# First graph stage: degrees and maxima on VectorE, counts on TensorE; more staging in the wide layers

## The chip, the cores and the metric

The kernel runs on one core of a Trainium2 chip. The metric is the device time of one execution in microseconds. Below, TensorE (PE) multiplies matrices, VectorE (DVE) works elementwise, ScalarE (ACT) applies functions, GpSimd (Pool) does the rest, and SyncE (SP) issues transfers.

## The reference

Four layers, each a graph step and a feed-forward step with a residual, on 1354 nodes of 256 features and one adjacency matrix with positive weights. Cut to the first two layers and the kind of the last:

```python
# graph step 0
rowsum = adj.sum(axis=1)
d = where(rowsum > 0, rowsum ** -0.5, 0.0)
x = x + relu((d[:, None] * adj * d[None, :]) @ ln(x) @ W + b)
# feed-forward 0: 8 experts of 512 hidden, two chosen per node
gates = top2(softmax(ln(x) @ Wg))
x = x + sum_e gates[:, e] * (gelu(ln(x) @ W1[e] + b1[e]) @ W2[e] + b2[e])
# graph step 1
head = (adj > 0) / max(sqrt(sum((adj > 0) ** 2, axis=-1)), 1e-12)
inc = adj + head
x = x + (inc @ ln(x)) / sum(inc, axis=-1)
# feed-forward 1: 8 experts of 1024 hidden, two chosen, and two shared ones
# feed-forward 3: 8 experts of 1024 hidden, two chosen
```

Layer 2 (attention over graph, then a state-space block) and graph step 3 are not touched by the change, but for the maximum of adj over one axis, which a later stage uses.

## The kernel before

Each engine has a program written out by hand, and semaphores tie the five together; every engine works strictly in its order, and so does each queue. The nodes lie in NT = 11 tiles of 128 rows, the last with 74. A tile of the transposed adjacency, `adj3[:, j, :]`, is 128 x 1354 in float32, and all 11 stay in SBUF (tile name adjT).

**First graph stage.** DVE makes the layer norm in two groups of tiles, 8 and 3 (`ln_stats`, `ln_apply`, lines 1363 to 1378; `own` lets DVE wait for its own last result). PE transposes (691) and multiplies by W (860) into two PSUM banks psY, and DVE copies each product to V (1677). Between these copies DVE runs `count_tile(j)` for tiles 0 to 6: `cnt` gathers how many entries are positive (1670), `mxp` the maximum (1671), both 128 x 1354 partial results per partition. Pool adds all tiles into `row` (579), PE sums `row` over partitions to the degrees (875), DVE forms `dinv` with a square root on ACT, scales V by it (1692), and PE runs the sum adj times V in `attend` (848), tile by tile in two banks. `take0(t)` on DVE (1701, 1703) takes each, adds the residual, and tiles 7 to 10 are counted there. Then Pool reduces `cnt` and `mxp` over partitions (584, 585). `head_norms`, in six pieces inside f0, turns the counts into reciprocal roots (1731, 1732), and `block1` builds adj + head for graph step 1. The transposes and the gate logits (708) of the next stage follow the layer norm.

**Routed blocks.** f0, f1 and f3 sort the nodes by expert into 18 blocks of one or two units (11 pairs, 7 singles). A block loads its expert's weights in pieces of 512 KB: in f0 one for each layer, in the wide f1 and f3 two each. A piece lands in a staging buffer, ACT or Pool makes its high half (`block_weights_hi`, 1069; `last_weights`, Pool, 614), DVE its low half (`weights_lo`, 1408), and that frees the buffer. `BUFFERS` gives how many there are, `ORDER` that the first-layer pieces of block k+1 are loaded ahead of the second-layer pieces of block k. A block also loads biases into one of `B_SLOTS` = 4 slots, free again after the output of block k-4; SP's order puts that wait ahead of the pieces. On PE a block runs the first layer (754) and, behind the first layer of the following block where the order says so, the second (770). On ACT `blocks` takes for each hidden pair p bias and gelu (1130) and the high half of the result (`hidden_hi`, 1106), and converts the second-layer pieces at the block's end. On DVE a block runs `weights_lo` and `block_input_lo` for the next block, `hidden_lo` (1542) for every p, `weights_lo` for its own second layer, and `output` of the block before (1553).

## Time and profile before

| | us |
|---|---|
| median of 3 runs (1770.51 to 1775.99) | 1773.66 |
| the profiled execution | 1766.2 |
| its span | 1764.4 |
| busy PE / DVE / ACT / POOL | 1363.0 / 1293.2 / 760.8 / 579.7 |

The span is the time between the first and the last instruction of the traced execution; busy times are shares of it on each engine and overlap. Rows of the trace below carry a start in us from the beginning of the span. A wait is idle time of an engine with the instruction that ended it.

### The profile page before, as it was taken

How to read it: one execution, taken by the hardware profiler on the slowest of the kernel's cores; microseconds unless marked ns; L12 is line 12 of the kernel's file. 1: busy time of each engine (PE TensorE's matmuls, PEld its weight loads, DVE VectorE, ACT ScalarE, POOL GpSimd, SP SyncE). 2: the span in 40 equal slices, each digit the busy share in tenths (PEclk: the TensorE clock that was granted, in tenths of full speed). 3: DMA queues.
4: the chain of work that ended last, by engine and by line, in shares of the span. 5: the costliest groups of instructions: out<-in, count | busy, mean ns of one | idle time of the engine just before them, and what ended most of it. 6: DMA issues, size and time to landing. Idle time of an engine off the chain costs nothing.

```text
span 1764.4 us, 21640 instructions
## 1 busy us (share of the span) xinstructions
PE 1363.0 (77%) x7944; PEld 978.7 (55%) x7944; DVE 1293.2 (73%) x1891; ACT 760.8 (43%) x1355; POOL 579.7 (33%) x348
## 2 busy tenths in 40 slices
PE   2692677398889899888947878798797999388983
PEld 2582565285778775566413333233556777367873
DVE  7656588867488885667579999999555556668785
ACT  1001567005377785222494545545251112167772
POOL 8003444000167650000005666656100000046762
PEclk7695799698899999899957999999899999589997
DMA  6002576302268873101000000000220000357884
GB/s 224 1 25 78 165 228 194 104 25 63 79 222 266 262 246 103 54 1 39 0 0 0 0 1 0 0 1 0 89 109 19 0 1 1 105 179 261 255 259 162
DMA packets 70726, 168.49 MB, mean 95 GB/s; under 512 B 16226, under 2 KB 37852, under 8 KB 70108
## 3 DMA queue, kind: packets, MB, share of 16 engines
q1 hardware_dynamic: 60716, 132.24, 23.5%
q0 software_dynamic: 9904, 34.87, 5.6%
q8 instruction: 63, 1.03, 0.2%
q14 instruction: 43, 0.35, 0.1%
HBM read 149.96 MB, written 17.12 MB: 95 GB/s over the span
## 4 chain that ended last, share of the span: by engine, by line
PE 34%; DVE 33%; DMA 11%; issue 9%; ACT 9%; POOL 2%; SPq 1%; DVEq 0%; ACTq 0%; POOLq 0%
PE psY L848 13%; DVE work L1883 11%; PE psY L812 4%; PE psH L797 4%; DMA stage<-in_w 4%; PE psY L860 3%; DMA xT<-in_w 3%; PE psY L770 3%; ACT xn L1130 2%; DVE wparts L1408 2%; PE psH L754 2%; DVE work L1878 2%; DMA adjT<-in_w 2%; DVE x L1582 2%; DVE xn L1378 1%
## 5 line engine op out<-in xcount | busy, mean ns | idle before, releaser
L661 POOL TENSOR_TENSOR work<-work,wparts 128x904 f32<-128x904 f32 x96 | 201.6, 2101 | 237.3 <-DVE work L1883 232.8
L770 PE MATMUL psY<-wparts,work 128*128 128x256 f16 x1740 | 211.3, 283 | 51.0 <-DVE wparts L1408 48.8
L754 PE MATMUL psH<-V,wparts 128*128 128x256 f16 (+1 forms) x2160 | 207.3, 255 | 25.4 <-DVE wparts L1408 16.0
L770 PEld LDWEIGHTS psY<-wparts,work 128*128 128x128 f16 x1740 | 174.0, 101 | 83.0 <-DVE wparts L1408 57.4
L982 PE MATMUL psH<-work,ident 128*128 128x452 f32 x384 | 176.6, 589 | 45.2 <-POOL work L661 31.1
L1883 DVE TENSOR_TENSOR_SCAN work<-psM,carry,work 128x452 f32<-128x452 f32 x192 | 206.3, 1134 | 0.0
L754 PEld LDWEIGHTS psH<-V,wparts 128*128 128x128 f16 x2160 | 178.7, 98 | 49.5 <-DVE wparts L1408 18.9
L1290 ACT ACTIVATE psM<-adjT,mA 128x452 f32<-128x452 f32 x192 | 123.1, 642 | 152.9 <-DVE work L1883 152.9
L595 POOL DMA_INDIRECT V<-xd_f,gi x32 | 40.9, 1277 | 339.3 <-DVEq L1527 330.7
L982 PEld LDWEIGHTS psH<-work,ident 128*128 128x128 f32 x384 | 69.2, 198 | 149.8 <-issue 72.5
L1542 DVE SCALAR_TENSOR_TENSOR work<-xn,work 128x512 f16<-128x512 f32 (+1 forms) x180 | 115.3, 671 | 45.6 <-ACT work L1106 45.4
L1408 DVE SCALAR_TENSOR_TENSOR wparts<-stage,wparts 128x1024 f16<-128x1024 f32 x102 | 127.7, 1257 | 24.4 <-ACT wparts L1069 18.1
L614 POOL TENSOR_SCALAR wparts<-stage 128x1024 f16<-128x1024 f32 x34 | 98.6, 2900 | 112.6 <-DMA stage<-in_w 101.5
L1130 ACT ACTIVATE xn<-psH,b 128x256 f32<-128x256 f32 (+1 forms) x360 | 133.0, 456 | 1.7 <-PE psH L754 1.6
L848 PE MATMUL psY<-xn,work 128*128 128x257 f32 (+3 forms) x484 | 108.5, 387 | 30.4 <-DVE xn L1378 28.9
L848 PE MATMUL psY<-V,adjT 128*128 128x256 f32 (+6 forms) x484 | 109.3, 389 | 12.0 <-DVE xT L1971 6.9
L848 PEld LDWEIGHTS psY<-xn,work 128*128 128x128 f32 (+3 forms) x484 | 91.5, 190 | 47.1 <-issue 29.1
L848 PEld LDWEIGHTS psY<-V,adjT 128*128 128x128 f32 (+3 forms) x484 | 92.0, 191 | 29.0 <-DVE xT L1971 7.7
L812 PE MATMUL psY<-wparts,work 128*128 128x256 f16 (+1 forms) x792 | 94.4, 281 | 17.4 <-DVE x L1625 17.3
L1069 ACT ACTIVATE wparts<-stage 128x1024 f16<-128x1024 f32 x68 | 73.4, 1087 | 71.8 <-DMA stage<-in_w 61.1
L1038 ACT ACTIVATE std<-var 128x8 f32<-128x8 f32 (+1 forms) x20 | 4.3, 214 | 219.5 <-DVE var L1368 219.5
L1106 ACT ACTIVATE work<-xn 128x512 f16<-128x512 f32 (+1 forms) x180 | 97.7, 590 | 0.0
(293 smaller groups left out, 2384.1 us busy)
## 6 DMA issues: line engine op xcount, KB each, us to landing
stage<-in_w SPq DMA_DIRECT2D x102, 512.0 KB, 4.1
xT<-in_w SPq DMA_DIRECT2D x36, 512.0 KB, 7.1
adjT<-in_w SPq DMA_DIRECT2D x36, 512.0 KB, 6.8
wparts<-in_w SPq DMA_DIRECT2D x18, 512.0 KB, 6.0
adjT<-in_adj SPq DMA_DIRECT2D x11, 677.0 KB, 16.5
adjT<-in_adj POOLq DMA_DIRECT2D x1, 7447.0 KB, 21.8
tmp<-in_b SPq DMA_DIRECT2D x30, 128.0 KB, 4.9
b<-in_b SPq DMA_DIRECT2D x28, 128.0 KB
```

Source lines behind the costliest of these rows:

```text
L614: nc.gpsimd.tensor_scalar(wp[fb][:, W_SLOT[stage_, k], 1, 0, PIECE:2 * PIECE], staged(stage_, b), WS, None, ALU.mult)\
L661: nc.gpsimd.tensor_tensor(hC[k % 2][:, b, :], hS[k % 2][:, b, :], Cs[k % 4].rearrange("p (o n) -> p o n", o=1).broadcast_to([P, 2, MW]), A ...
L754: last = nc.tensor.matmul(psH[i % H_BANKS][:, f % 2 * w:(f % 2 + 1) * w], wp[fb][:, ws, 0, wq, (kk * fb + f) * P:(kk * fb + f + 1) * P], x ...
L770: last = nc.tensor.matmul(psY[y % Y_BANKS][:, 0:D], hB[fb][s][hq][:, f, h * P:(h + 1) * P], wp[fb][:, ws, 1, wq, f * D:(f + 1) * D], start ...
L812: last = nc.tensor.matmul(psY[(y0 + i) % Y_BANKS][0:rows(t), 0:D], hT[fb][(s * NC + c + half) % 2][hq][:, f, n_ * P:n_ * P + rows(t)], wp[ ...
L848: last = nc.tensor.matmul(psY[y % Y_BANKS][0:rows(t), 0:cols], src(j)[0:rows(j), t * P - off:t * P - off + rows(t)], values[0:rows(j), j, ...
L982: last = nc.tensor.matmul(psH[d][:, 0:MW], ident[:, :], hC[k % 2][:, d, :], start=(n == 0), stop=(n == DS - 1))
L1130: last = nc.scalar.activation(hraw[:, g % 4, f % 2 * w:(f % 2 + 1) * w], psH[i % H_BANKS][:, f % 2 * w:(f % 2 + 1) * w], func, bias=b1[:, ...
L1290: nc.scalar.activation(psA[s % 2][:, 0:MW], delta[:, d, c * MW:(c + 1) * MW], ACT.Exp, scale=mA3[:, n, d:d + 1])\
L1408: stt(lo, staged(stage_, STAGED[q][0]), WS, hi, ALU.mult, ALU.subtract).then_inc(w_split, 1)
L1542: stt(lo, hraw[:, g % 4, 0:2 * UW[k] * P].rearrange("p (f n) -> p f n", f=2), HS, hi, ALU.mult, ALU.subtract).then_inc(h_split, 1)
L1883: nc.vector.tensor_tensor_scan(hS[k % 2][:, d, :], psA[s % 2][:, 0:MW], dBx[k % 2][:, d, :], carry[:, n * DB + d:n * DB + d + 1], ALU.mult ...
```

## The change

It does three things. In the first graph stage, DVE adds the tiles for the degrees and takes the maxima as they land, right behind the layer norm. ACT copies the projected tiles to V and scales the tiles 6 to 10 of it; DVE scales 0 to 5. The counting follows the degrees, two tiles ahead and then one in each `take0`. The sum of the counts over partitions is made by three matmuls with a broadcast weight of ones (a new stage "cnt"), which stand between the last two tiles of `attend`, and ACT takes their roots on the way to `row`. One reduction over partitions is left on Pool, for the maxima, into `work`; ACT copies its result to V and later to `row`. `block1` multiplies by the root instead of dividing, since a factor for each row cancels in the ratio.

```diff
-            for j in range(1, NT):
-                pool.wait_ge(adj_in[j], DMA)
-                if j > 1:
-                    pool.wait_ge(tile_sum, j - 1)
-                nc.gpsimd.tensor_tensor(row[:, 0:N], adj3[:, 0, :] if j == 1 else row[:, 0:N], adj3[:, j, :], ALU.add)\
...
-            pool.wait_ge(part_done, 1)
+            pool.wait_ge(tile_max, 1)
+            pool.wait_ge(v_ready, 2)
+            pool.partition_all_reduce(mx_all, mxp, P, bass.bass_isa.ReduceOp.max).then_inc(all_done, 1)
...
             pool.wait_ge(y_used, Y_BANKS + Y0["f0"])
-            pool.partition_all_reduce(nB, cnt, P, bass.bass_isa.ReduceOp.add).then_inc(all_done, 1)
-            pool.partition_all_reduce(row[:, 0:N], mxp, P, bass.bass_isa.ReduceOp.max).then_inc(all_done, 1)
```

On PE and ACT:

```diff
-            pe.wait_ge(tile_sum, NT - 1)
+            pe.wait_ge(tile_sum, 1)
...
-            pe.wait_ge(v_ready, 1)
-            attend(y, range(NT), lambda j: adj3[:, j, :], 0, V3, D)
+            y = attend(y, range(NT - 1), lambda j: adj3[:, j, :], 0, V3, D, v_ready)
+            pe.wait_ge(part_done, 1)
+            i = H0["cnt"]
+            for c in range(NC):
+                pe.wait_ge(h_used, i + 1)
+                nc.tensor.matmul(psH[i % H_BANKS][:, 0:CHUNK_W[c]], ones[:, 0:1].broadcast_to([P, P]),
+                                 cnt[:, c * CW:c * CW + CHUNK_W[c]], start=True, stop=True).then_inc(h_done, 1)
+                i += 1
+            attend(y, (NT - 1,), lambda j: adj3[:, j, :], 0, V3, D)
```

```diff
+            for t in range(NT):
+                y = Y0["g0"] + t
+                act.wait_ge(y_done, y + 2)
+                nc.scalar.activation(V3[0:rows(t), t, 0:D], psY[y % Y_BANKS][0:rows(t), 0:D], ACT.Copy).then_inc(y_used, 1)
             act.wait_ge(deg_max, 1)
             nc.scalar.activation(dsq[:, :], dinv[:, :], ACT.Sqrt).then_inc(deg_root, 1)
+            act.wait_ge(dinv_set, 1)
+            act.wait_ge(y_used, Y_BANKS + Y0["g0"] + NT)
+            for t in range(J_GROUPS[1][0], NT):
+                r = rows(t)
+                if t == NT - 1:
+                    act.wait_ge(v_ready, 1)
+                last = nc.scalar.activation(V3[0:r, t, 0:D], V3[0:r, t, 0:D], ACT.Copy, scale=dinv[0:r, t:t + 1])
+            last.then_inc(v_ready, 1)
             ln_root("f0", (0,))
+            act.wait_ge(deg_done, 1)
+            for c in range(NC):
+                take(H0["cnt"] + c, nB[:, c * CW:c * CW + CHUNK_W[c]], CHUNK_W[c], ACT.Sqrt)
...
-            nc.scalar.activation(nB, nB, ACT.Sqrt).then_inc(cnt_root, 1)
+            act.wait_ge(y_done, Y0["g0"] + 2 * NT + 1)
+            nc.scalar.activation(mx, mx_all, ACT.Copy).then_inc(mx_kept, 1)
...
+            act.wait_ge(blk, 2 * NC)
+            nc.scalar.activation(row[:, 0:N], mx, ACT.Copy).then_inc(mx_back, 1)
```

On DVE (`wide` and `own` as before):

```diff
+                if j == 0:
+                    own(ts(cnt, adj3[:, 0, :], 0.0, None, ALU.is_gt))
+                else:
+                    own(stt(cnt, adj3[:, j, :], 0.0, cnt, ALU.is_gt, ALU.add))
+                if j == NT - 1:
+                    dve.sem_inc(part_done, 1)
...
+            for j in range(NT):
                 dve.wait_ge(adj_in[j], DMA)
-                if j == 0:
-                    ts(cnt, adj3[:, 0, :], 0.0, None, ALU.is_gt)
-                    own(nc.vector.tensor_copy(mxp, adj3[:, 0, :]))
-                else:
-                    stt(cnt, adj3[:, j, :], 0.0, cnt, ALU.is_gt, ALU.add)
+                if j == 1:
+                    own(tt(row[:, 0:N], adj3[:, 0, :], adj3[:, 1, :], ALU.add))
+                    own(tt(mxp, adj3[:, 0, :], adj3[:, 1, :], ALU.max))
+                elif j:
+                    own(tt(row[:, 0:N], row[:, 0:N], adj3[:, j, :], ALU.add))
+                    if j == NT - 1:
+                        dve.sem_inc(tile_sum, 1)
...
-            EARLY = 7
-            for t in range(NT):
-                y = Y0["g0"] + t
-                dve.wait_ge(y_done, y + 2)
-                nc.vector.tensor_copy(V3[0:rows(t), t, 0:D], psY[y % Y_BANKS][0:rows(t), 0:D]).then_inc(y_used, 1)
-                if t < EARLY:
-                    count_tile(t)
+            dve.sem_inc(tile_max, 1)
...
+            dve.sem_inc(dinv_set, 1)
...
-            for i, r in ((slice(0, NT - 1), P), (slice(NT - 1, NT), LAST)):
-                v = V3[0:r, i, 0:D]
-                last = tt(v, v, dinv[0:r, i].unsqueeze(2).broadcast_to([r, i.stop - i.start, D]), ALU.mult)
-            own(last)
-            dve.sem_inc(v_ready, 1)
...
+            n = J_GROUPS[0][1]
+            tt(V3[:, 0:n, 0:D], V3[:, 0:n, 0:D], dinv[:, 0:n].unsqueeze(2).broadcast_to([P, n, D]), ALU.mult).then_inc(v_ready, 1)
+            count_tile(0)
+            count_tile(1)
...
-                if t < NT - EARLY:
-                    count_tile(EARLY + t)
-                    if t == NT - EARLY - 1:
-                        dve.sem_inc(part_done, 1)
+                if t + 2 < NT:
+                    count_tile(t + 2)
```

```diff
-            def head_norms(i):
...
-                    dve.wait_ge(all_done, 2)
-                    dve.wait_ge(cnt_root, 1)
-                own(ts(n, n, 1e-12, None, ALU.max))
-                own(nc.vector.reciprocal(n, n))
+            def head_norms():
...
+                dve.wait_ge(h_used, H_BANKS + H0["cnt"] + NC)
+                own(ts(nB, nB, 1.0, None, ALU.max))
             def block1(dst, av, w, c, n):
-                own(stt(dst, av, 0.0, wide(nB[:, c * CW:c * CW + w], n, w), ALU.is_gt, ALU.mult))
-                return tt(dst, dst, av, ALU.add)
+                own(tt(dst, av, wide(nB[:, c * CW:c * CW + w], n, w), ALU.mult))
+                return stt(dst, av, 0.0, dst, ALU.is_gt, ALU.add)
...
-                if 3 <= k < 9:
-                    head_norms(k - 3)
+                if k == 3:
+                    head_norms()
+                    dve.wait_ge(mx_kept, 1)
...
+                if t == GROUPS[0][-1]:
+                    dve.wait_ge(mx_back, 1)
```

Second, f1 has 6 staging buffers instead of 4, f3 8:

```diff
-BUFFERS = {"f0": 4, "da": 2, "f1": 4, "dz": 2, "f2": 2, "f3": 4}
+BUFFERS = {"f0": 4, "da": 2, "f1": 6, "dz": 2, "f2": 2, "f3": 8}
...
+        wide_stage = {"f0": [wflat[:, 8 * PIECE:12 * PIECE].bitcast(F32)], "f1": [xT[:, 0:2 * PIECE], work[:, 6144:6144 + 2 * PIECE]],
+                      "f3": [adjT[:, 2 * i * PIECE:2 * (i + 1) * PIECE] for i in range(3)]}
...
+                    if at == 4 and stage_ == "f1":
+                        sp.wait_ge(y_done, Y0["da"] + NT + 1)
```

Third, the order in a routed block: ACT converts the first of a block's own second-layer pieces behind the gelu of pair p = `firsts`, ahead of the last one or more `hidden_hi`; waits of ACT move to where they are needed; DVE converts its low half in the middle of the `hidden_lo`.

```diff
+                    if p == 0 and k >= 2:
+                        act.wait_ge(y_done, Y0[stage_] + U0[k - 1] + 1)
+                    elif p == 0 and stage_ == "f1":
+                        act.wait_ge(y_done, Y0["da"] + CHUNK_T[1][-1] + 2)
...
-                    act.wait_ge(b_in[b], 2 * DMA * loads)
...
-                    if k >= 2:
-                        act.wait_ge(y_done, Y0[stage_] + U0[k - 1] + 1)
-                    elif stage_ == "f1":
-                        act.wait_ge(y_done, Y0["da"] + CHUNK_T[1][-1] + 2)
...
+                    act.wait_ge(b_in[b], 2 * DMA * loads)
...
+                        if p == firsts:
+                            block_weights_hi(stage_, k, firsts)
                     hidden_hi(k, pairs - 1)
-                    block_weights_hi(stage_, k, firsts)
...
+                        if p == half - 1:
+                            weights_lo(stage_, k, half)
                     for i in range(half, n):
-                        weights_lo(stage_, k, i)
+                        if i > half:
+                            weights_lo(stage_, k, i)
```

What stands on Pool in the first graph stage, before, from the last of the ten adds on (ISA without operands sets up a library, ISA with operands at 584 and 585 is the reduction over partitions):

```order
L579 TENSOR_TENSOR row<-row,adjT 128x1354 [waits tile_sum,adj_in9]
L579 TENSOR_TENSOR row<-row,adjT 128x1354 [waits tile_sum,adj_in10]
L584 ISA
L584 ISA V<-work 128x1354 [waits y_used,part_done]
L585 ISA row<-work 128x1354
L587 DMA gw<-in_g2n 128x512
L588 DMA bias<-in_bias 128x256
```

And after:

```order
L586 ISA
L586 ISA work<-work 128x1354 [waits v_ready,tile_max]
L589 DMA gw<-in_g2n 128x512 [waits y_used]
L590 DMA bias<-in_bias 128x256
L597 DMA work<-xd_f,gi 128x256 [waits all_done,h_done,xd_out,idx_set]
```

The adds are gone, one reduction is left, and its waits are for the maxima and the scaled V.

DVE from the end of the layer norm on, before:

```order
L1661 MEMSET deg 128x11 [waits ln_out]
L1677 COPY V<-psY 128x256 [waits y_done,chain]
L1667 TENSOR_SCALAR work<-adjT 128x1354 [waits adj_in0]
L1668 COPY work<-adjT 128x1354
L1677 COPY V<-psY 128x256 [waits y_done,chain]
L1670 SCALAR_TENSOR_TENSOR work<-adjT,work 128x1354 [waits adj_in1]
L1671 TENSOR_TENSOR work<-work,adjT 128x1354
```

And after:

```order
L1695 MEMSET deg 128x11 [waits ln_out]
L1710 TENSOR_TENSOR row<-adjT 128x1354 [waits adj_in1,adj_in0,chain]
L1711 TENSOR_TENSOR work<-adjT 128x1354 [waits chain]
L1713 TENSOR_TENSOR row<-row,adjT 128x1354 [waits adj_in2,chain]
L1716 TENSOR_TENSOR work<-work,adjT 128x1354 [waits chain]
```

Copies and counts have left this place; sums and maxima take turns, tile by tile, and wait for tiles alone.

DVE in a routed block of f1, before (1542 is `hidden_lo`, 1408 `weights_lo`, 1553 `output`):

```order
L1532 SCALAR_TENSOR_TENSOR V<-psM,V 128x256 [waits xb_hi]
L1542 SCALAR_TENSOR_TENSOR work<-xn,work 128x512 [waits h_hi] x4
L1408 SCALAR_TENSOR_TENSOR wparts<-stage,wparts 128x1024 [waits w_hi_act]
L1553 SCALAR_TENSOR_TENSOR V<-psY,b 128x256 [waits y_done,z_out1,b_in0]
L1408 SCALAR_TENSOR_TENSOR wparts<-stage,wparts 128x1024 [waits w_hi_pool]
L1553 SCALAR_TENSOR_TENSOR xT<-psY,b 128x256 [waits y_done,z_out2,b_in0]
```

And after (1573, 1439, 1584 are the same helpers):

```order
L1563 SCALAR_TENSOR_TENSOR V<-psM,V 128x256 [waits xb_hi]
L1573 SCALAR_TENSOR_TENSOR work<-xn,work 128x512 [waits h_hi] x2
L1439 SCALAR_TENSOR_TENSOR wparts<-stage,wparts 128x1024 [waits w_hi_act]
L1573 SCALAR_TENSOR_TENSOR work<-xn,work 128x512 [waits h_hi] x2
L1584 SCALAR_TENSOR_TENSOR V<-psY,b 128x256 [waits y_done,z_out1,b_in1]
L1439 SCALAR_TENSOR_TENSOR wparts<-stage,wparts 128x1024 [waits w_hi_pool]
```

The conversion that waits for w_hi_act, the first piece of the second layer, stands between the two halves of the hidden rows.

## Rows read from the trace of the kernel before

**Rows 1.** Timeline, first graph stage: start, busy us, engine line op out<-in xcount.
```profile
17.15 29.83 POOL L579 TENSOR_TENSOR row<-row,adjT 128x1354 f32<-128x1354 f32 x9
...
18.43 7.80 DVE L1378 TENSOR_SCALAR xn<-x,mv,rstd 128x256 f32<-128x256 f32 x3
...
36.26 3.95 DVE L1670 SCALAR_TENSOR_TENSOR work<-adjT,work 128x1354 f32<-128x1354 f32 x1
...
57.22 2.07 PE L860 MATMUL psY<-gw,xT 128*128 128x256 f32 x4 [1.34 <-DVE V L1677]
58.56 1.56 DVE L1671 TENSOR_TENSOR work<-work,adjT 128x1354 f32<-128x1354 f32 x1
60.16 0.42 DVE L1677 COPY V<-psY 128x256 f32<-128x256 f32 x1
...
67.62 2.73 PE L875 MATMUL psM<-ones,row 128*128 128x1 f32 x22
...
71.57 3.16 DVE L1692 TENSOR_TENSOR V<-V,dinv 128x2560 f32<-128x2560 f32 x2
```

**Rows 2.** Timeline over a longer stretch, the attention sum of that stage.
```profile
74.84 54.34 PE L848 MATMUL psY<-V,adjT 128*128 128x256 f32 x242 [4.49 <-DVEq L1694]
```

**Rows 3.** Timeline of the end of the first graph stage.
```profile
130.01 8.11 POOL L584 PARTITION_ALL_REDUCE V<-work  x1 [83.03 <-DVE tmp L1701]
...
131.72 4.42 DVE L1368 TENSOR_SCALAR var<-mv 128x3 f32<-128x3 f32 x1
...
136.63 5.87 DVE L1378 TENSOR_SCALAR xn<-x,mv,rstd 128x256 f32<-128x256 f32 x3
138.03 4.33 POOL L585 PARTITION_ALL_REDUCE row<-work  x1
...
144.68 6.14 PE L708 MATMUL psM<-wgate,xT 128*128 128x8 f32 x28 [0.58 <-ACT xT L1042]
```

**Rows 4.** Timeline of the same steps ahead of the first wide stage.
```profile
396.98 0.17 DVE L1368 TENSOR_SCALAR var<-mv 128x3 f32<-128x3 f32 x1
...
399.59 1.06 DVE L1378 TENSOR_SCALAR V<-x,mv,rstd 128x256 f32<-128x256 f32 x3
```

**Rows 5.** Chain that ended last: start us, us, engine, tile, line, count.
```profile
1366.63 4.54 PE psH L1005 x12
```

**Rows 6.** Timeline of Pool, the first gather of the first mixture stage.
```profile
173.76 1.98 POOL L595 DMA_INDIRECT work<-xd_f,gi  x1 [30.24 <-DVEq L1527]
```

**Rows 7.** Waits in f1, 482 to 665: us in total, times, longest us.
```profile
ACT wparts L1069 <- DMA xT<-in_w: 36.9, 27, 3.5
...
PE psY L770 <- DVE wparts L1408: 17.1, 8, 3.9
...
POOL wparts L614 <- issue: 8.5, 1, 8.5
```

**Rows 8.** Timeline inside f1, one routed block.
```profile
565.18 0.42 DVE L1553 SCALAR_TENSOR_TENSOR V<-psY,b 128x256 f32<-128x256 f32 x1
...
567.44 0.93 SPq L487 DMA_DIRECT2D xT<-in_w  x2
...
572.42 1.23 DVE L1408 SCALAR_TENSOR_TENSOR wparts<-stage,wparts 128x1024 f16<-128x1024 f32 x1
...
573.90 1.21 DVE L1408 SCALAR_TENSOR_TENSOR wparts<-stage,wparts 128x1024 f16<-128x1024 f32 x1
574.41 1.06 ACT L1069 ACTIVATE wparts<-xT 128x1024 f16<-128x1024 f32 x1 [2.02 <-DMA xT<-in_w]
...
575.17 5.42 PE L770 MATMUL psY<-wparts,work 128*128 128x256 f16 x48 [2.54 <-DVE wparts L1408]
```

**Rows 9.** Waits in f3, 1538 to 1740.
```profile
PE psY L770 <- DVE wparts L1408: 17.6, 10, 3.9
```

**Rows 10.** Page, part 6, DMA issues: KB each, median us to landing.
```profile
xT<-in_w SPq DMA_DIRECT2D x36, 512.0 KB, 7.1
```

**Rows 11.** Groups of instructions by line: busy, mean ns | idle before.
```profile
L1732 DVE RECIPROCAL V<-V 128x226 f32<-128x226 f32 (+1 forms) x6 | 9.4, 1565 | 0.2
```

More of the change, by code:

```diff
@@ L76 @@
     ("g0", T_ITEMS, 2 * NT),
+    ("cnt", NC, 0),
     ("t_f0", T_ITEMS, 0),
@@ L114 @@
 W_HI = []
-_loads, _held, _his = [0] * 4, [None] * 4, {"act": 0, "pool": 0}
+_loads, _held, _his = [0] * 8, [None] * 8, {"act": 0, "pool": 0}
 ORDER = {}
@@ L285, in build @@
               4: wflat[:, 0:8 * PIECE].rearrange("p (s w q n) -> p s w q n", s=2, w=2, q=2)}
-        wide_stage = {"f0": wflat[:, 8 * PIECE:12 * PIECE].bitcast(F32), "f1": xT[:, 0:2 * PIECE],
-                      "f3": adjT[:, 0:2 * PIECE]}
+        wide_stage = {"f0": [wflat[:, 8 * PIECE:12 * PIECE].bitcast(F32)], "f1": [xT[:, 0:2 * PIECE], work[:, 6144:6144 + 2 * PIECE]],
+                      "f3": [adjT[:, 2 * i * PIECE:2 * (i + 1) * PIECE] for i in range(3)]}
         def staged(stage_, b):
-            return stage[:, b, :] if b < 2 else wide_stage[stage_][:, (b - 2) * PIECE:(b - 1) * PIECE]
+            return stage[:, b, :] if b < 2 else wide_stage[stage_][b // 2 - 1][:, b % 2 * PIECE:(b % 2 + 1) * PIECE]
         hraw = xn[:, :, :].rearrange("p t n -> p (t n)")[:, 0:4 * CW].rearrange("p (r n) -> p r n", r=4)
@@ L294, in build @@
         mxp = work[:, 4096 + N:4096 + 2 * N]
+        mx_all = work[:, 8192:8192 + N]
+        mx = V[:, 0:N]
         cmp = [V[:, N + 704 * i:N + 704 * (i + 1)] for i in range(2)]
-        nB = V[:, 0:N]
+        nB = row[:, 0:N]
         iota_j = dsp[:, 0:P]
@@ L388, in build @@
         b_in = [sem(f"b_in{s}") for s in range(B_SLOTS)]
-        st_in = [sem(f"st_in{s}") for s in range(4)]
+        st_in = [sem(f"st_in{s}") for s in range(8)]
         w_hi = {"act": sem("w_hi_act"), "pool": sem("w_hi_pool")}
@@ L423, in build @@
         tile_sum = sem("tile_sum")
+        tile_max = sem("tile_max")
         part_done = sem("part_done")
         all_done = sem("all_done")
-        cnt_root = sem("cnt_root")
+        mx_kept = sem("mx_kept")
+        mx_back = sem("mx_back")
         deg_done = sem("deg_done")
@@ L429, in build @@
         deg_root = sem("deg_root")
+        dinv_set = sem("dinv_set")
         v_ready = sem("v_ready")
@@ L620, in blocks @@
                 if stage_ == "f0":
-                    pool.wait_ge(all_done, 2)
+                    pool.wait_ge(all_done, 1)
+                    pool.wait_ge(h_done, H0["cnt"] + NC)
                 gather(stage_, 0)
@@ L913, in _ @@
             y = project(Y0["g2"], uT3, g2k[:, 0], KD, D)
-            pe.wait_ge(v_ready, 2)
+            pe.wait_ge(v_ready, 3)
             for c in range(NC):
@@ L1206, in _ @@
             first_weights_hi("dz", 1)
+            act.wait_ge(w_split, Q["f1", NB - 1, PIECES["f1"] - 1] + 1)
             dense("dz", ACT.Gelu, lambda s, c: None)
```

4 lines of the change are left out of this document (removed).

## Prediction

> **What bounds the kernel now.** I read the timeline first, because the change rewrites one stage, and then the waits of the two wide mixture stages. In the first graph stage [rows 1] TensorE stands still for most of the time between 28 and 75 us: DVE copies each projected tile out of PSUM, counts and takes maxima between the copies, and Pool adds up the column sums until 46.98. The reader is to see two things. DVE is slow while Pool adds (7.80 us for three normalising operations, 3.95 for one of the tile operations), and quick once Pool is still (1.56). And the end of the stage is fixed by TensorE: its attention sum of 242 matmul rows lasts 54.34 us and cannot begin before the scaled projection is there, at 74.84 [rows 2]. Behind it comes a tail [rows 3], in which Pool's two reductions over partitions run beside the last layer norm. `var` takes 4.42 us there and the three normalising operations 5.87; the same two rows of the first wide stage, with Pool still, take 0.17 and 1.06 [rows 4]. In the wide stages f1 and f3 the matmuls of the second layer wait for DVE's converted weights, 17.1 us over 8 waits [rows 7] and 17.6 over 10 [rows 9].
>
> **First graph stage, up to the attention sum.** Removed are Pool's ten adds, the 11 copies on DVE (they go to ScalarE) and the counting from before the degrees. Added on DVE are ten adds. With Pool still, the three normalising operations from 18.43 on last 1.06 as in [rows 4], so group 1 of the layer norm ends at 19.5 instead of 26.2. Then come 20 tile operations, sum and maximum in turn, each 1.56 long and 1.60 from start to start (58.56 to 60.16 in [rows 1]); the last add is the 19th, so it ends at 19.6 + 19 x 1.60 = 50.0. They do not wait for data: Pool took the same tiles 3.31 us apart from 17.15 on without a gap in that row, and DVE asks for each of them later. The projection is hidden under this loop: 11 tiles of 2.07 (57.22 in [rows 1]) from about 22 on end near 45, ScalarE copying behind it (0.42 for such a copy on DVE). If that cover failed, attention would slide by the part beyond 56. Then 22 rows of degree matmuls: 2.73 in [rows 1], where TensorE had been at work just before; here it has idled some 5 us, and 28 small matmuls after an idle stretch took 6.14 [rows 3], 0.219 each, so 22 x 0.219 = 4.8. I take 4.8; the other end is 2.73. They end at 54.8. From the end of the degree matmuls to the scaling was 1.22 before (70.35 to 71.57) and stays. Scaling was 3.16 for eleven tiles; DVE now does six, 3.16 x 6/11 = 1.7, and ScalarE the other five beside it, by the copy row 5 x 0.42 = 2.1, needed only from the seventh matmul on. Attention begins at 54.8 + 1.2 + 1.7 + 0.1 = 57.8 instead of 74.84: **-17.0**, with ends -15 (that the loop starts 2 us later) and -19 (warm degree matmuls).
>
> **Beside and behind the sum.** Three matmuls with a broadcast weight now stand on TensorE between attention tiles 9 and 10, and wait for the count of the last tile. Products in full precision stand in the trace as two rows each, so these are six. The nearest row is twelve that bring out 512 columns in 4.54, six of them 2.27 [rows 5]. By the attention row, 54.34 / 242 = 0.225 for 256 columns, six of 512 take 2.7, and 5.4 at half the clock. I take +2.3 (2.3 to 5.4). The counting itself hides in the sum: one tile operation of 1.6 and two short ones for each 4.9 us of attention; nothing but these three matmuls and tile 10 is queued behind that wait. The single reduction over partitions starts near 58, where its rows of 8.11 and 4.33 [rows 3] slow DVE's first two counts. At the worst DVE is held to 66, takes tile 0 at 68.5 and TensorE, with two banks, loses 1 us: 0 (0 to +1). The gathers that need its result stand at 173.76 [rows 6].
>
> In the tail nothing runs on Pool any more: 4.42 - 0.17 + 5.87 - 1.06 = **-9.1**, since `var`, the normalising and the transposes behind them are one chain. First stage together: -17.0 + 2.3 - 9.1 = -23.8.
>
> A rule of the Trainium skill speaks against the reduction: its page GPSIMD Engine Reference, section 3.2 on cross-partition work, gives 247.7 us for a reduction along partitions at 128 x 2048. By length that is an estimate of 164 us for 1354 columns. The rows of 8.11 and 4.33 disagree with it by a factor of twenty or more, for this form of the instruction; the sum goes by the rows.
>
> **f0.** Six reciprocals (9.4 us in all, [rows 11]) go, and one of them at most lay on the chain. The converted second-layer weights stand in front of the last hidden half on DVE instead of behind it, which moves 0.7 us from one operand of the same matmuls to the other. I take -1 (-3 to +2).
>
> **The wide stages f1 and f3.** Two edits meet here. The order: [rows 8] shows one block. TensorE could start its second layer at 572.63 and does at 575.17, since DVE converts the two second-layer pieces (572.42 and 573.90) only when all hidden halves are done; the change puts the first of them in the middle of the block. That takes 1.23 us off this end of the block where the piece has landed, half of the 2.54. Eight waits in f1 at 1.2, two of them shorter than that, make -8. Ten in f3, three of them short, -9. The staging, 4 buffers to 6 and 8: the second-layer pieces no longer wait for DVE's conversions two blocks earlier, so they land before the middle of the block, which the order needs. The first-layer pieces gain little, since their bias slot holds them: output of an earlier block at 565.18, their issue at 567.44, 1.8 after its end, ScalarE at work on them at 574.41 after a wait of 2.02. I take nothing more for it than -1 in each stage. Of the 17.1 us, the wait behind Pool's 8.5 us of reloading [rows 7] stays. f1 -9 (0 to -17), f3 -10 (0 to -18).
>
> **Sum.** -23.8 - 1 - 9 - 10 = -43.8. The profiled execution took 1766.2 (span 1764.4 and 1.8 around it), so 1722.4 by it; the median shown lies 7.5 above that execution, so 1729.9 as a median. I forecast **1730**.
>
> **Rivals.** (a) *Only the first stage gains.* The bias slot holds each block's first pieces, and the wide stages run at the pace of that loop whatever the order inside: for it speaks ScalarE's wait for first-layer pieces, 36.9 us in 27 waits [rows 7]; against it, that the row at 575.17 names DVE. Then -24.8: 1749. (b) *The wide stages become bound by TensorE.* All of 17.1 and 17.6 goes, and some of the 7.1 us of landing [rows 10], for which the second-layer loads in front of the first-layer ones are to blame: -24.8 - 34.7 = -59.5, so 1714. The 8.5 us reload speaks against the whole. (c) *The landing slows the first loop.* DVE's slow rows before 47 are put down to Pool above; if the landing tiles were to blame for those up to 28, the three normalising operations and some four tile operations stay slow: 4 x (3.95 - 1.56) = +9.6, so 1740. (d) *Slower: a late second-layer piece now holds the middle of a block.* ScalarE and DVE work in order, and the conversion stands ahead of the last activations and hidden halves of the same block; before, a late piece held only what came behind them. A piece issued with the first-layer pieces at 568.4 would be wanted near 580, some 12 us later, against 7.1 of landing; each us beyond is paid in up to 36 blocks, 36 us, less the 19 not gained either. It decides from a landing of 12.8 us: 0.7 x 36 = 25 cancels the first stage. At 13 us it is +36 - 25 = +11, about 1785. The row at 7.1 speaks against it. (e) *The reduction over partitions is long*, by the rule above: ended near 222 instead of 66, it would hold the gathers of 173.76 by 48 us or more, -44 + 48 = +4 at the least, 1778.
>
> **How the numbers follow.** Forecast 0.51; (a) 0.22; (b) 0.17; (c) 0.05; (d) 0.04, half of it about even and half slower; (e) 0.01. The range takes in (a), (b) and (c) with about 3 us for the median of few runs: 1711 to 1753. A measurement of this kernel can tell about 0.3% from no change, 5 us. Faster by more 0.95, within it 0.02, slower 0.03.
>
> **What would show it.** Right: the attention sum begins near 58 and ends near 114.5, with three 512-column matmuls of about 2.3 us in it; DVE's tile operations are 1.6 apart from 20 on; `var` back to 0.2 us before the last transposes; waits of the second layer for DVE of some 8 us in each wide stage instead of 17. Wrong: tile operations still near 4 us after Pool has gone; degree matmuls that wait for the projection; a row of ScalarE waiting for second-layer pieces in the middle of blocks; the old waits under another name, the bias slot's above all.

## The result, and the profile after

The changed kernel takes 1717.28 us in the median of four runs (1714.32 to 1720.95), against 1772.09 for the kernel before (four runs, 1768.76 to 1775.99); the ratio of the two is 0.9691, with a 95% interval of 0.9659 to 0.9723. The change is faster by 55 us. The forecast was 1730, its range 1711 to 1753.

The profiled execution of the changed kernel has a span of 1717.8, 46.6 shorter than the one of before. The table cuts both spans, and those of the experiments that time the rest, at places that all of them have: the last gate logits of a stage, and the first addition that combines the two experts of a node. Each entry is the difference of two such starts or ends in the timeline.

| us | first stage, to the logits | f0 | step 1, to the logits | f1 with the shared experts | layer 2 and step 3 | f3 |
|---|---|---|---|---|---|---|
| before | 150.8 | 172.7 | 86.0 | 290.4 | 815.8 | 234.1 |
| before, second trace | 151.0 | 170.7 | 85.4 | 292.6 | 818.0 | 235.0 |
| after | 127.6 | 169.4 | 85.5 | 281.9 | 818.8 | 219.9 |
| first stage only | 127.5 | 170.0 | 86.1 | 294.1 | 818.2 | 237.2 |
| staging only | 153.9 | 173.4 | 86.3 | 280.9 | 815.3 | 222.8 |
| order only | 150.0 | 173.4 | 85.4 | 292.0 | 813.8 | 233.8 |
| staging and order | 150.1 | 172.6 | 85.9 | 278.2 | 814.3 | 219.2 |
| after, five bias slots | 126.9 | 147.3 | 85.5 | 273.0 | 818.0 | 213.5 |
| before, five bias slots | 154.2 | 150.6 | 85.8 | 290.2 | 815.6 | 240.1 |

The first stage of the kernel before appears at two lengths, near 151 and near 154, in kernels that do not change it; the last section shows where the 3 us lie. Each row is a single trace, and these scatter: in the five rows with the old staging, f1 lies between 290.2 and 294.1 and f3 between 233.8 and 240.1. From before to after the first stage gives 23.2, f0 3.3, f1 8.5 and f3 14.2, and layer 2 with step 3 takes 3.0 back.

The first stage in the timeline of the changed kernel (start us, busy us, engine line, operation), to be held against [rows 1]:

```profile
18.51 1.06 DVE L1409 TENSOR_SCALAR xn<-x,mv,rstd 128x256 f32<-128x256 f32 x3
...
19.74 1.57 DVE L1710 TENSOR_TENSOR row<-adjT 128x1354 f32<-128x1354 f32 x1
...
21.74 11.99 PE L863 MATMUL psY<-gw,xT 128*128 128x256 f32 x44 [0.58 <-ACT xT L1053]
...
48.62 1.57 DVE L1713 TENSOR_TENSOR row<-row,adjT 128x1354 f32<-128x1354 f32 x1
...
50.39 4.65 PE L878 MATMUL psM<-ones,row 128*128 128x1 f32 x22 [16.66 <-DVEq L1715]
...
56.37 1.76 DVE L1731 TENSOR_TENSOR V<-V,dinv 128x1536 f32<-128x1536 f32 x1
...
58.91 4.19 POOL L586 PARTITION_ALL_REDUCE work<-work  x1 [50.52 <-ACT V L1198]
```

The normalising operations take 1.06 instead of 7.80, and VectorE's additions and maxima 1.57 from the first one on. The last addition starts at 48.62, the degree matmuls take the longer of the two times that the forecast had (4.65, at a granted clock of 0.50), the scaling of six tiles takes 1.76, and the reduction of the maxima runs at 58.91 beside the attention sum. That sum, the count matmuls within it, its last tile and the gate logits, from the chain that ended last (start us, us, what):

```profile
58.27 50.51 PE psY L851 x220
108.78 2.27 PE psH L887 x6
111.06 4.76 PE psY L851 x22
121.63 5.98 PE psM L711 x28
```

[Rows 2] began at 74.84, this sum at 58.27; three products take 2.27 between its tiles. In the tail, `var` and the normalising operations, against [rows 3]:

```profile
118.36 0.17 DVE L1399 TENSOR_SCALAR var<-mv 128x3 f32<-128x3 f32 x1
...
119.01 1.06 DVE L1409 TENSOR_SCALAR xn<-x,mv,rstd 128x256 f32<-128x256 f32 x3
```

In the wide stages TensorE's waits for second-layer weights, 17.1 and 17.6 us in [rows 7] and [rows 9], are these in f1 (us in total, times, longest):

```profile
PE psY L773 <- DVE wparts L1439: 9.6, 6, 4.8
```

and in f3:

```profile
PE psY L773 <- DVE wparts L1439: 5.8, 4, 2.5
```

### The profile page after: what moved, and what is told of

Its sections match the earlier page's. It is cut to its first block, busy times and chain, and to the rows that moved or that the text cites. A ratio compares the mean times of both kernels' runs of the same rounds, so it can differ in the third digit from the quotient of the medians.

```text
span 1717.8 us, 21633 instructions
## 1 busy us (share of the span) xinstructions
PE 1357.0 (79%) x7950; PEld 978.5 (57%) x7950; DVE 1261.6 (73%) x1877; ACT 768.4 (45%) x1374; POOL 546.2 (32%) x337
## 3 DMA queue, kind: packets, MB, share of 16 engines
q1 hardware_dynamic: 60716, 132.24, 23.2%
## 4 chain that ended last, share of the span: by engine, by line
PE 38%; DVE 35%; ACT 9%; issue 9%; DMA 8%; SPq 1%; POOL 1%; DVEq 0%; ACTq 0%; POOLq 0%
PE psY L851 12%; DVE work L1919 11%; PE psH L800 4%; PE psY L773 4%; PE psY L815 4%; PE psH L757 4%; PE psY L863 3%; DVE wparts L1439 3%; DMA stage<-in_w 3%; ACT xn L1141 2%; DVE work L1914 2%; DVE x L1616 2%; ACT wparts L1080 1%; DVE work L1573 1%; PE psH L936 1%
## 5 line engine op out<-in xcount | busy, mean ns | idle before, releaser
L664 POOL TENSOR_TENSOR work<-work,wparts 128x904 f32<-128x904 f32 x96 | 201.8, 2102 | 237.2 <-DVE work L1919 232.5
L773 PE MATMUL psY<-wparts,work 128*128 128x256 f16 x1740 | 203.2, 276 | 25.6 <-DVE wparts L1439 19.8
L773 PEld LDWEIGHTS psY<-wparts,work 128*128 128x128 f16 x1740 | 170.0, 99 | 52.7 <-DVE wparts L1439 29.4
L851 PE MATMUL psY<-V,adjT 128*128 128x256 f32 (+6 forms) x484 | 112.9, 397 | 11.0 <-DVE xT L2007 7.8
L1439 DVE SCALAR_TENSOR_TENSOR wparts<-stage,wparts 128x1024 f16<-128x1024 f32 x72 | 89.3, 1251 | 19.8 <-ACT wparts L1080 19.3
L815 PEld LDWEIGHTS psY<-wparts,work 128*128 128x128 f16 (+1 forms) x792 | 80.3, 103 | 31.9 <-DVE x L1659 19.9
L1914 DVE TENSOR_TENSOR work<-wparts,psY 128x1808 f32<-128x1808 f32 x48 | 96.5, 2011 | 1.1 <-PE psY L973 0.9
L1080 ACT ACTIVATE wparts<-stage 128x1024 f16<-128x1024 f32 x59 | 62.4, 1072 | 75.7 <-DMA stage<-in_w 64.1
```

The costliest lines, as they stand in the source:

```text
L664: nc.gpsimd.tensor_tensor(hC[k % 2][:, b, :], hS[k % 2][:, b, :], Cs[k % 4].rearrange("p (o n) -> p o n", o=1).broadcast_to([P, 2, MW]), A ...
L773: last = nc.tensor.matmul(psY[y % Y_BANKS][:, 0:D], hB[fb][s][hq][:, f, h * P:(h + 1) * P], wp[fb][:, ws, 1, wq, f * D:(f + 1) * D], start ...
L815: last = nc.tensor.matmul(psY[(y0 + i) % Y_BANKS][0:rows(t), 0:D], hT[fb][(s * NC + c + half) % 2][hq][:, f, n_ * P:n_ * P + rows(t)], wp[ ...
L851: last = nc.tensor.matmul(psY[y % Y_BANKS][0:rows(t), 0:cols], src(j)[0:rows(j), t * P - off:t * P - off + rows(t)], values[0:rows(j), j, ...
L1439: stt(lo, staged(stage_, STAGED[q][0]), WS, hi, ALU.mult, ALU.subtract).then_inc(w_split, 1)
L1914: tt(dBx[k % 2], u[:, :, c * MW:(c + 1) * MW], wide(psB[:, 0:MW], DB, MW), ALU.mult).then_inc(m_db, 1)
```

## The experiments

### The first stage alone

The first group of the change's edits on the kernel before; the staging and the routed blocks as they were.

```diff
-            pool.wait_ge(part_done, 1)
+            pool.wait_ge(tile_max, 1)
...
+                    own(tt(row[:, 0:N], row[:, 0:N], adj3[:, j, :], ALU.add))
```

> Only the rewrite of the first graph stage with its counts (and the shorter head_norms); staging and order of the routed blocks as before. Theory A (the forecast's sum, first stage -23.8 and f0 -1): 25 us faster than before, ratio about 0.986, and the wide stages as long as before (f1 from the end of the dense part to the end of its last second layer 185 us). Rival B (the medians moved 55 us, the profiled executions only 47, so the first stage is worth more than its trace shows): 30 us or more faster, ratio 0.983 or less.

Measured: median 1748.87, ratio 0.9860 (0.9839 to 0.9882), some 25 us. The table has the first stage at 127.5 and f0 2.7 shorter; the wide stages are not shorter but 3.7 and 3.1 longer in this one trace, about what single traces scatter. By the runs theory A holds.

### The staging alone

```diff
-BUFFERS = {"f0": 4, "da": 2, "f1": 4, "dz": 2, "f2": 2, "f3": 4}
+BUFFERS = {"f0": 4, "da": 2, "f1": 6, "dz": 2, "f2": 2, "f3": 8}
```

> Only the staging: f1 with 6 and f3 with 8 buffers, order and first stage as before. Theory A (the gain of the wide stages comes from the order, staging gives some -1 in each): ratio 0.998 to 1.000. Rival B (the staging is what counts, since loads start a block earlier and neither ScalarE nor Pool waits for them): 10 us or more faster, ratio 0.994 or less, with ScalarE's waits for first-layer pieces in f1 down from 36.9 us to below 15.

Measured: median 1746.61, ratio 0.9830 (0.9808 to 0.9852). Theory A falls; the staging alone is worth at least as much as the first stage. In the trace f1 is 9.5 and f3 11.3 shorter. TensorE's wait in f1 without any change of order:

```profile
PE psY L776 <- DVE wparts L1415: 9.9, 4, 5.7
```

ScalarE's waits for pieces there add up to 15.8 us (6.0, 5.4 and 4.4 by buffer), against 36.9 in [rows 7]; that is a little over the 15 that rival B gave. How it comes about is read from SP. Before, SP issued the second-layer pieces right ahead of the next block's first-layer pieces (this row, and 567.44 in [rows 8]):

```profile
563.38 2.25 SPq L487 DMA_DIRECT2D stage<-in_w  x2
```

With the staging it issues the first-layer pair first and the second-layer pair right behind it:

```profile
558.65 0.85 SPq L490 DMA_DIRECT2D work<-in_w  x2
559.61 1.15 SPq L490 DMA_DIRECT2D stage<-in_w  x2
```

and ScalarE is at work on the first of this pair 4.4 us after its issue, where it was 7.0 in [rows 8] (567.44 to 574.41):

```profile
563.06 1.06 ACT L1075 ACTIVATE wparts<-work 128x1024 f16<-128x1024 f32 x1 [1.74 <-DMA work<-in_w]
```

This pair is the quickest one of the stage. Over all blocks of f1 in which ScalarE waited for the first of the pair, the time from its issue is 7.0 us in the median before (13 blocks, 5.4 to 7.7) and 6.5 with the staging (9 blocks, 4.4 to 7.0). The larger part is that the pair goes out earlier: from its issue to the moment when ScalarE is free for it, it has 5.8 us in the median instead of 4.7.

### The order alone

```diff
+                        if p == firsts:
+                            block_weights_hi(stage_, k, firsts)
                     hidden_hi(k, pairs - 1)
-                    block_weights_hi(stage_, k, firsts)
...
+                        if p == half - 1:
+                            weights_lo(stage_, k, half)
```

> Only the order of the routed blocks on ScalarE and VectorE, with 4 staging buffers and the first stage as before. Theory A (order is what counts): 12 to 17 us faster, ratio 0.990 to 0.993, TensorE's waits for the second layer's weights in f1 near 9 us. Rival B (order without staging makes the second-layer piece late in the middle of a block): no gain or slower, ratio 0.999 to 1.01, with ScalarE waiting for stage pieces.

Measured: median 1767.24, ratio 0.9961 (0.9938 to 0.9983), between the two theories. The trace shows f1 and f3 where they were, and TensorE's wait in f1 only a little down:

```profile
PE psY L770 <- DVE wparts L1409: 13.9, 8, 3.1
```

So the order by itself is worth 3 to 11 us by the runs and about nothing in the one trace; it does not bring the 17 us that the forecast gave to it.

### Staging and order together

```diff
-BUFFERS = {"f0": 4, "da": 2, "f1": 4, "dz": 2, "f2": 2, "f3": 4}
+BUFFERS = {"f0": 4, "da": 2, "f1": 6, "dz": 2, "f2": 2, "f3": 8}
...
+                        if p == half - 1:
+                            weights_lo(stage_, k, half)
```

> Staging and order together, first stage as before. By the forecast -19 and some of f0, ratio about 0.989; if the two edits only add up, it is the sum of the two runs above; if they need each other, clearly more than that sum. If the 8 us by which the medians moved more than the profiled executions lie here, 27 us, ratio 0.985.

Measured: median 1737.84, ratio 0.9791 (0.9773 to 0.9809). The product of the two single ratios is 0.9792: they add up and do not need each other, and together they are worth more than either figure of the expectation. In the trace f1 is 2.7 and f3 3.6 shorter than with the staging alone, so behind the staging the order does show, if hardly above the scatter. With the first stage's 0.9860 the product would be 0.9654; the changed kernel has 0.9691, with an interval from 0.9659, so some us may be lost between the parts, but the runs do not show it.

### Five bias slots

The changed kernel with a fifth buffer for the biases of a block.

```diff
-B_SLOTS = 4
+B_SLOTS = 5
...
+        b2x = sb("b2x", [P, D])
```

> The changed kernel with five bias slots instead of four, so that the first-layer pieces of a block wait for the output of five blocks before. Theory A (after the change the bias slot is what holds the loads back, since SP issues them right behind an output): f3, whose 8 buffers leave room, is 4 to 8 us shorter, f1 with 6 buffers less; ratio to before 0.963 to 0.967. Rival B (TensorE and the order on VectorE bind the wide stages now): as the changed kernel, ratio 0.969, both stages within 2 us of 282 and 220.

Measured: median 1681.29, ratio 0.9506 (0.9484 to 0.9529), 36 us below the median of the changed kernel and well below the ratio that theory A gave. f3 is 6.4 shorter, as theory A said; f1 8.9, more than it said; and f0, which the expectation left out, 22.1. What SP waits for tells why. In f1 before, over the stretch of [rows 7] (us in total, times, longest), a row that the prediction should have had:

```profile
SPq L487 <- DVE wparts L1408: 116.2, 47, 10.3
```

All of SP's waiting in this stretch was for staging buffers. In the routed blocks of f1 after the change:

```profile
SPq L484 <- DVE V L1584: 35.1, 8, 5.4
SPq L484 <- DVE xT L1584: 28.7, 6, 5.3
SPq L494 <- DVE wparts L1439: 27.4, 21, 5.3
SPq L494 <- PE psY L815: 22.8, 1, 22.8
```

63.8 us of it are now for the output that frees a bias slot (line 484), and 27.4 for buffers; the 22.8 are one wait at the head of the stage, which the change adds because the two new buffers of f1 lie in space of `work` that the dense layer ahead uses. With five slots:

```profile
SPq L495 <- DVE wparts L1440: 105.5, 62, 17.0
```

it is for buffers again, but early enough: TensorE waits for second-layer weights once in f1, at its start.

```profile
PE psY L774 <- DVE wparts L1440: 5.3, 1, 5.3
```

### Five bias slots in the kernel before

```diff
-B_SLOTS = 4
+B_SLOTS = 5
```

> The kernel before with five bias slots and nothing else. Theory A (f0 is held by the bias slot alone, the wide stages by staging and bias slot together, so that each of the two limits has to be lifted for the other to show): f0 some 20 us shorter as in the changed kernel with five slots, f1 and f3 within 5 us of the kernel before (290 and 234); ratio 0.985 to 0.991. Rival B (the bias slot alone held all three): f1 and f3 shorter by 10 us or more each, ratio 0.975 or less.

Measured: median 1753.66, ratio 0.9886 (0.9853 to 0.9919). f0 is 22.1 shorter, f1 the same (290.2), f3 6.0 longer. Theory A holds but for that last 1 us: f0 was held by the bias slot, the wide stages by the staging first and by the bias slot only behind it. SP's waits say the same. In f0 before, 58.8 us of them were for outputs that free a bias slot and 23.3 for buffers; with five slots only the wait for buffers is left:

```profile
SPq L488 <- DVE wparts L1409: 63.1, 26, 9.3
```

In f3 after the change, with four slots, the bias slot has the larger share:

```profile
SPq L484 <- DVE work L1584: 72.2, 14, 8.6
SPq L494 <- DVE wparts L1439: 28.2, 15, 12.2
```

### Six buffers in f3

```diff
-BUFFERS = {"f0": 4, "da": 2, "f1": 6, "dz": 2, "f2": 2, "f3": 8}
+BUFFERS = {"f0": 4, "da": 2, "f1": 6, "dz": 2, "f2": 2, "f3": 6}
```

> The changed kernel with 6 staging buffers in f3 instead of 8. Theory A (with four bias slots a load is held by the bias slot before it is held by the seventh or eighth buffer): f3 takes as long as with 8, 220 us, ratio 0.969. Rival B (every buffer counts): f3 2 to 7 us longer, ratio 0.970 to 0.973.

Measured: median 1719.85, ratio 0.9713 (0.9690 to 0.9735), with f3 at 218.8 against 219.9 with eight. The ratio lies in rival B's range, but its interval overlaps that of the changed kernel, so the times do not decide. f3 in the trace is not longer, as theory A has it: with four bias slots no gain from the seventh and eighth buffer is seen.

### Pool's additions put back

```diff
+            for j in range(1, NT):
+                pool.wait_ge(adj_in[j], DMA)
...
+                nc.gpsimd.tensor_tensor(scr, adj3[:, 0, :], adj3[:, j, :], ALU.add).then_inc(scr_sum, 1)
             pool.wait_ge(tile_max, 1)
```

> The changed kernel with ten additions of adjacency tiles put back on Pool in the first stage, into a scratch area that nobody reads. Theory A (Pool's additions slow VectorE, whatever VectorE does): VectorE's tile operations take some 3.9 us instead of 1.57 until Pool is through near 47, the three normalising ones 7.8, and the attention sum begins near 78 instead of 58.3. Rival B (the landing tiles were what slowed VectorE): tile operations of 1.6, the sum near 58.

Its timeline:

```profile
14.27 35.10 POOL L592 TENSOR_TENSOR work<-adjT 128x1354 f32<-128x1354 f32 x10 [5.87 <-DMA adjT<-in_adj]
...
18.61 7.47 DVE L1418 TENSOR_SCALAR xn<-x,mv,rstd 128x256 f32<-128x256 f32 x3
...
26.25 3.83 DVE L1719 TENSOR_TENSOR row<-adjT 128x1354 f32<-128x1354 f32 x1
...
50.82 1.57 DVE L1722 TENSOR_TENSOR row<-row,adjT 128x1354 f32<-128x1354 f32 x1
...
79.73 4.58 PE L860 MATMUL psY<-V,adjT 128*128 128x256 f32 x10 [3.23 <-DVE V L1740]
```

Theory A: 7.47 for the three normalising operations, 3.83 and more for the tile operations until Pool is done at 49.37, 1.57 from there on, and the sum at 79.73, 21.5 later. The landing tiles have no part in it: in the changed kernel the operations take 1.06 and 1.57 while they land (DMA share 1.01 from 18 to 22 us, 1.02 from 22 to 26). So rival (c) of the prediction falls as well. One execution was timed, 1740.4.

### Reductions put back into the tail

```diff
             pool.wait_ge(y_used, Y_BANKS + Y0["f0"])
+            for i in range(2):
+                pool.partition_all_reduce(scr, mxp, P, bass.bass_isa.ReduceOp.max).then_inc(scr_sum, 1)
+                pool.wait_ge(scr_sum, i + 1)
```

> The changed kernel with two reductions over partitions put back on Pool behind the last attention tile, into a scratch area that nobody reads. Theory A (Pool's reductions slow the last layer norm on VectorE): the last var takes over 4 us again instead of 0.17, the three normalising operations over 5 instead of 1.06, and the gate logits end 8 to 10 us later than in the changed kernel (127.6). Rival B (something else held those rows): logits near 128.

```profile
116.17 8.71 POOL L592 PARTITION_ALL_REDUCE work<-work  x2 [52.93 <-DVE tmp L1745]
...
118.03 0.83 DVE L1404 TENSOR_SCALAR var<-mv 128x3 f32<-128x3 f32 x1
...
119.34 5.69 DVE L1414 TENSOR_SCALAR xn<-x,mv,rstd 128x256 f32<-128x256 f32 x3
```

The logits end at 133.4 instead of 127.6, 5.8 later and not 8 to 10; `var` takes 0.83 and not over 4, the normalising operations 5.69. One execution was timed, 1723.04. The mechanism of theory A holds, its size does not, and the rows say why: two reductions of maxima take 8.71 together, where the one of counts took 8.11 and that of maxima 4.33 [rows 3]. In both kernels VectorE gets through when Pool does: 125.03 against 124.88 here, 142.50 against 142.36 in [rows 3]. Read from these two cases, the price is how long Pool's reductions outlast the moment when VectorE could have been done, some 5 us of the 5.8 here (124.88 against 120.07 in the changed kernel).

### A wait that the change emptied

The change counts `v_ready` once more in the first stage and moves the waits of later stages from 2 to 3 in step 2, but not that of step 3, which stays at 3 and is now met long before. Its sum over V begins without the 0.64 us that it waited before:

```diff
-            pe.wait_ge(v_ready, 3)
+            pe.wait_ge(v_ready, 4)
             pe.wait_ge(adj_again, DMA)
```

> The changed kernel with one number more: TensorE's wait ahead of the sum over V in graph step 3 asks for v_ready 4 instead of 3 (the change counts v_ready once more in the first stage and leaves this wait as it was, so it no longer waits for the last copies of that stage). Theory A (the sum runs 0.6 us earlier without the wait, TensorE then idles 4.1 instead of 3.2 us, and its clock falls): the next sum's 88 rows take 19.4 us again instead of 21.9, with a granted clock of 1.00 at its start, and the span is 2 to 3 us shorter by that. Rival B (the longer row comes from something else in the changed kernel): still 21.9.

TensorE's timeline there (start us, busy us, then in brackets the idle time ahead and who ended it), before:

```profile
1381.45 9.84 PE L848 MATMUL psY<-V,adjT 128*128 128x258 f32 x44 [0.64 <-DVEq L1943]
1394.53 29.00 PE L848 MATMUL psY<-V,adjT 128*128 128x258 f32 x132 [3.23 <-DVE xT L1971]
```

after:

```profile
1345.50 9.78 PE L851 MATMUL psY<-V,adjT 128*128 128x258 f32 x44
1359.38 31.42 PE L851 MATMUL psY<-V,adjT 128*128 128x258 f32 x132 [4.11 <-DVE xT L2007]
```

with the wait put right:

```profile
1346.19 9.84 PE L851 MATMUL psY<-V,adjT 128*128 128x258 f32 x44 [0.64 <-DVEq L1979]
1359.27 29.00 PE L851 MATMUL psY<-V,adjT 128*128 128x258 f32 x132 [3.24 <-DVE xT L2007]
```

The second sum waits for VectorE in any case. Without the wait TensorE idles 4.11 in front of it, with it 3.24, and the sum is 2.4 us longer in the first case (31.42 against 29.00). The granted clock (the third number from the end of the row, in parts of full speed) in the first 3.6 us of it, after:

```profile
1359.40:1363.00 3.60, 3.60 (x9) 2.84 (x10) 0.33 (x1) 1.90 (x1) 0.00 (x0) 0.50 0.00 0
```

and with the wait put right:

```profile
1359.30:1363.00 3.70, 3.70 (x17) 3.26 (x18) 0.31 (x1) 1.88 (x1) 0.00 (x0) 1.00 0.00 0
```

Theory A holds. Layer 2 and step 3 take 815.3 instead of 818.8. The median is 1715.93, ratio 0.9683 (0.9656 to 0.9710), which the runs cannot tell from 0.9691.

### Both together

```diff
-B_SLOTS = 4
+B_SLOTS = 5
...
-            pe.wait_ge(v_ready, 3)
+            pe.wait_ge(v_ready, 4)
```

> The changed kernel with five bias slots and the wait for v_ready 4 ahead of the sum in graph step 3. If the two gains add up: 2.5 to 3.5 us below the kernel with five slots alone, that is 1678, ratio 0.948 to 0.950.

Measured: median 1681.45, ratio 0.9482 (0.9452 to 0.9513). That is no different from five slots alone, so the expected 2.5 to 3.5 us on top do not show; layer 2 and step 3 are 2.7 shorter in the trace, and f0, f1 and f3 together 2.4 longer. With five slots, with or without the wait, the kernel is 5% faster than the one before and some 2% faster than the changed one.

### The kernel before, once more

Nothing is changed.

> The kernel before, once more, for a second trace of it. The median of its runs lies 7.5 us and more above the execution whose trace the prediction used. Theory A (executions differ by what the weight loads of the wide stages meet): a trace of an execution nearer to the median has f1 and f3 together 5 us or more longer than 290.4 and 234.1, with the first stage the same to 1 us. Rival B (the difference lies in the first stage or spreads over all): f1 and f3 within 2 us.

One execution was timed, 1769.25, with a span of 1767.5. The 3.1 us over the first trace lie in f1 (+2.2), layer 2 and step 3 (+2.2) and f3 (+1.0), with f0 2.0 shorter. That is neither theory; what makes the median run of this kernel longer than its two traced ones stays open.

## Why the prediction was right, point by point

**The first stage** came out as its steps said. Group 1 of the layer norm ended at 19.6 (19.5 forecast), the last addition at 50.2 (50.0), the degree matmuls took 4.65 (4.8; TensorE had idled 16.66 us ahead of them, not some 5), the scaling 1.76 (1.7), and the sum began at 58.27 (57.8). It took 55.3 in its two parts instead of 54.34, at a granted clock of 0.50 in its first 4.7 us where before it was 0.65 in the first 5.2. Its three count products took 2.27, the tail gave 9.1 from the last attention tile to the last transposes (129.19 to 142.56 before, 115.82 to 120.12 after, 13.4 to 4.3). Together 23.2 against 23.8. That Pool was the cause in both places is shown by two runs, one of which puts 21.5 us back and the other 5.8. The Trainium skill, in SBUF — State Buffer, section Who interferes with whom and its terms, has VectorE and GpSimd share one pair of ports that one instruction holds to its end while the other blocks. The rows agree that the two get in each other's way: 3.83 is a 1.57 and some 2.3 of waiting. That the one waits for the other's end they do not show throughout: `var` of [rows 3] ends at 136.14, beside a reduction that runs on to 138.12. The reduction that is left takes 4.19. The rule of the Trainium skill that the prediction weighed (GPSIMD Engine Reference, section 3.2) would have made it an estimated 164 us; the measurement decides. The sum of rival (c) left out the 6.7 us of the normalising operations that its own condition keeps slow; the rival fell all the same.

**f0** gave 3.3 where -1 was taken, just outside the stated -3; the run with the first stage alone has 2.7 of it, so it is not the order of the blocks. One trace of before has f0 2.0 shorter than the other, so this is no more than about right.

**The wide stages** gave 8.5 and 14.2 where 9 and 10 were forecast, and this agreement is luck: it hides a wrong step. The prediction put -17 on the order and -2 on the staging. Alone, the order brings about nothing in the trace and 0.4% by the runs, and the staging 1.7%, 21 us in the trace (9.5 and 11.3 where -1 and -1 stood). The step that failed is the sentence that the first-layer pieces gain little because their bias slot holds them. It was read from one loop of [rows 8], where the issue at 567.44 follows an output by 1.8 us. But SP works in order: what held it was the second-layer pair in front, which waits for a buffer; 116.2 us of SP's waiting in f1 were for buffers, and none for a bias slot. More buffers let SP run up to the next bias slot. The order of the pairs in the queue is the same, but SP now stops ahead of a first-layer pair and not between the two, so that each burst begins with the first-layer pair, which goes out some 1 us earlier for ScalarE. Rival (b) named the second-layer loads in front of the first-layer ones, and had 0.17. Its own condition, that all of TensorE's waits go, did not come about: 9.6 and 5.8 us of them are left. One of these, 4.8 us at the start of f1, is the one behind Pool that the prediction kept. What the prediction calls reloading shows in the traces only as idle time of Pool that no releaser ends (8.5 us before, 10.9 after), behind two rows MODIFY_POOL_CONFIG (at 482.3 in the trace of before).

**The bias slot** of rival (a) was real, but one limit further on: it held f0 before, and after the change it holds all three stages, as the prediction's last sign of being wrong had it. The 36 us that a fifth slot brings on top were in no case of the prediction.

**The time.** By the traces the sum was 2.8 short (43.8 against 46.6). The other 9.9 of the 12.7 between 1730 and 1717.28 come from the last step, the 7.5 us added to go from the profiled execution to a median: the profiled execution of before is short for its kernel, whose runs here reach from 1763.36 to 1785.2, and that of after, 1719.7, lies 2.4 above its median. What was added as a constant is the scatter of one kernel; by the median alone rival (b)'s 1714 came nearer than the forecast. Some 3 us of that scatter may be the two lengths of the first stage, of which the trace used had the shorter. The 3.0 us that layer 2 and step 3 took back were not foreseen; 2.4 of them are the emptied wait.

## What to carry to other kernels

An in-order queue that issues loads is held by the first thing in it that waits: before pricing a deeper buffer, read that queue's own waits for the whole stage, and ask which limit is next, since lifting one of two limits shows only as far as the other. A reduction or an addition on Pool beside short VectorE work on the path slowed VectorE here by 5.8 and by 21.5 us, so it belongs beside long work of another engine, as the last reduction does here beside the attention sum. When a counter of a semaphore gains a step, every later wait on it has to be counted again; one that is left behind is met early, orders nothing any more, and shows only as a changed idle time.

## What the runs showed of the hardware

The same instructions of the first stage ran in two ways: of the six traces of kernels with the old first stage, four have the degree matmuls at 2.4 to 2.7 us and two at 4.52. In the trace of before its 22 rows of degree matmuls took 2.73 [rows 1] and the attention sum 54.34 [rows 2]; in the kernel with the staging alone, which does not touch them, they took 4.52 (timeline) and the sum 55.62 (chain), and the logits came 3.1 us later:

```profile
67.69 4.52 PE L881 MATMUL psM<-ones,row 128*128 128x1 f32 x22
```

```profile
76.69 55.62 PE psY L854 x242
```

The granted clock was 0.50 in both from 64.0 to 67.6; in the degree matmuls it was, in the kernel before,

```profile
67.60:70.40 2.80, 2.75 (x23) 2.64 (x21) 0.43 (x2) 0.00 (x0) 0.00 (x0) 0.88 0.03 6
```

and in the kernel with the staging alone

```profile
67.60:72.20 4.60, 4.60 (x23) 4.43 (x22) 0.42 (x1) 0.00 (x0) 0.00 (x0) 0.50 0.02 4
```

What decides between the two was not tried; the changed kernel, whose TensorE idles 16.66 us ahead of its degree matmuls, had the long form (4.65) in its trace.

An idle time of 4.11 us in front of a sum left TensorE at a granted clock of 0.50 (1.2 of 2.4 GHz) for its start, one of 3.24 us at 1.00, in the same place of two programs that differ in that one wait: 2.4 us for 0.9 us of idling. And a reduction over partitions of the counts by addition took 8.11 us, where those of the same size by maximum took 4.33, 4.19 and half of 8.71; whether the operation alone makes the difference was not tried.
